# Two attention phases on one core: regrouping the order of TensorE's work within each step

## The edit

In each step the loop now issues up to three scores, then all items of the step, then the fourth score, and last the weighing of the values. Before, a share of the items stood behind each score, and the weighing behind the second score (behind the first where E is 1). With E = 1 the new order is score, items, weighing. Instructions, operands, buffers and waits are otherwise the same.

```diff
                 items = list(beside.get(s, ()))
-                for e in range(E):
+
+                for e in range(min(3, E)):
                     if 0 <= s < NS * GG:
                         score(s, e)
-                    if e == min(1, E - 1) and 0 <= s - PVLAG < NS * GG:
-                        weigh(s - PVLAG)
-                    take = (len(items) + E - 1 - e) // (E - e)
-                    for item in items[:take]:
-                        kind, g, c, pair = item
-                        if kind == "scores":
-                            if g not in loaded:
-                                loaded.add(g)
-                                pe.wait_ge(stk_loaded[g % NPAR], 16 * N_LOAD * (g // NPAR + 1))
-                            score_max(g, c, pair, bank[item])
-                        else:
-                            transposes(kind, g, c, bank[item])
-                    items = items[take:]
+                for kind, g, c, pair in items:
+                    if kind == "scores":
+                        if g not in loaded:
+                            loaded.add(g)
+                            pe.wait_ge(stk_loaded[g % NPAR], 16 * N_LOAD * (g // NPAR + 1))
+                        score_max(g, c, pair, bank[kind, g, c, pair])
+                    else:
+                        transposes(kind, g, c, bank[kind, g, c, pair])
+                for e in range(min(3, E), E):
+                    if 0 <= s < NS * GG:
+                        score(s, e)
+                if 0 <= s - PVLAG < NS * GG:
+                    weigh(s - PVLAG)
```

## The computation

```python
# first layer: 16 heads of 16, keys and queries in blocks of 32 that attend only to themselves
scores = jnp.einsum('bghqd,bghkd->bghqk', q, k) / head_dim ** 0.5
w = jax.nn.softmax(scores, axis=-1)
return jnp.einsum('bghqk,bghkd->bghqd', w, v)
# second layer: B=2, T=2048, 16 heads of 16, causal
scores = jnp.einsum('bqhd,bkhd->bhqk', q, k) / jnp.sqrt(jnp.float32(D))
scores = jnp.where(causal, scores, jnp.float32(-1e+30))
p = jax.nn.softmax(scores, axis=-1)
y = jnp.einsum('bhqk,bkhd->bqhd', p, v).reshape(B, T, C)
```

## Baseline

| | |
|---|---|
| timed runs | 2241.18 us median (2238.77 to 2243.62) |
| profiled execution | span 2239.4 us |
| TensorE matmul busy | 1813.8 us, 81% |
| VectorE busy | 1231.4 us, 55% |
| ScalarE busy | 993.0 us, 44% |
| block-local attention | about 210 to 450 us of the span |
| causal attention | about 700 to 1680 us of the span |
| in it, first to last weighing of the values | 781.7 to 1674.0 us |

### Profiler output for the unedited kernel

The page is one execution under the profiler, slowest core; times in us unless marked ns, Lnnn a source line. Parts: engine busy times, 40 slices in busy tenths (PEclk is TensorE's granted clock), DMA queues, the critical chain, the costliest instruction groups (busy, mean ns, idle before and its releaser), DMA issues. The chain is left out here.

```text
span 2239.4 us, 33438 instructions
## 1 busy us (share of the span) xinstructions
PE 1813.8 (81%) x12012; PEld 858.1 (38%) x12012; DVE 1231.4 (55%) x2659; ACT 993.0 (44%) x1989; POOL 372.4 (17%) x381
## 2 busy tenths in 40 slices
PE   6945777716773699999999999999988539999998
PEld 4632333403442132323232323232327526666665
DVE  5724434248871987888787878787806302112221
ACT  3531333413452166666676767676673301111111
POOL 3661000034566000000000000000000230000000
PEclk9977999958896599999999999999998569999999
DMA  3359788360435521607050404040007451111110
GB/s 126 114 129 132 95 107 117 38 185 11 150 132 131 74 81 19 158 14 154 7 94 4 65 4 64 4 65 4 8 6 236 135 105 36 34 36 36 35 36 18
DMA packets 183269, 167.72 MB, mean 75 GB/s; under 512 B 97825, under 2 KB 156961, under 8 KB 182082
## 3 DMA queue, kind: packets, MB, share of 16 engines
q1 hardware_dynamic: 172866, 149.73, 32.2%
q0 software_dynamic: 8080, 13.14, 2.5%
q10 hardware_dynamic: 2160, 2.70, 0.4%
HBM read 101.52 MB, written 64.39 MB: 74 GB/s over the span
## 5 line engine op out<-in xcount | busy, mean ns | idle before, releaser
L687 DVE TENSOR_REDUCE mxTB<-PS 128x1 f32<-128x512 f32 (+3 forms) x1280 | 693.3, 603 | 187.0 <-PE PS L765 93.9
L660 ACT ACTIVATE PRTB<-PS 128x512 f32<-128x512 f32 (+3 forms) x1280 | 608.4, 537 | 277.0 <-PE PS L810 156.3
L810 PE MATMUL PS<-stkTB 128*128 128x512 bf16 (+7 forms) x1280 | 379.9, 353 | 4.3 <-ACT PRTB L660 3.6
L839 PE MATMUL PS<-PRTB,V 128*17 128x512 f32 (+3 forms) x2560 | 296.0, 534 | 31.6 <-ACT OTTB L668 31.6
L759 PE MATMUL PS<-stkTB 64*128 64x512 bf16 (+3 forms) x1280 | 237.0, 367 | 39.9 <-DVE mxTB L687 20.3
L1231 PE MATMUL PS<-WV,xTD 128*128 x560 | 249.0, 598 | 0.9 <-DVE xTD L1183 0.9
L759 PEld LDWEIGHTS PS<-stkTB 64*128 64x128 bf16 x1280 | 61.8, 93 | 337.0 <-DVE mxTB L687 230.2
L1201 DVE TENSOR_TENSOR uD<-sgD,PS 128x1024 f32<-128x1024 f32 x35 | 42.7, 1221 | 258.7 <-PE PS L1231 258.7
L810 PEld LDWEIGHTS PS<-stkTB 97*128 97x128 bf16 (+1 forms) x1280 | 112.5, 97 | 181.8 <-ACT PRTB L660 125.0
L1231 PEld LDWEIGHTS PS<-WV,xTD 128*128 128x128 f32 x560 | 104.9, 192 | 120.1 <-issue 120.0
L691 DVE TENSOR_REDUCE mxTA<-PS 128x4 f32<-128x512 f32 x128 | 81.8, 687 | 113.9 <-PE PS L774 111.2
(11 more groups left out here) (166 smaller groups left out, 2238.4 us busy)
## 6 DMA issues: line engine op xcount, KB each, us to landing
stkTA<-ptA_dram SPq DMA_DIRECT2D x192, 128.0 KB, 11.1
stkTB<-ptB_dram SPq DMA_DIRECT2D x192, 128.0 KB, 9.8
ptA_dram<-PBPA SPq DMA_DIRECT2D x8, 1536.0 KB, 6.2
ptB_dram<-PBPB SPq DMA_DIRECT2D x8, 1536.0 KB, 6.0
xs_dram<-ZRTB SPq DMA_DIRECT2D x5, 1795.5 KB, 19.4
xsD<-xs_dram SPq DMA_DIRECT2D x35, 256.5 KB, 2.7
WV<-wv_dram SPq DMA_DIRECT2D x4, 2048.0 KB, 12.0
XPA<-x_dram SPq DMA_DIRECT2D x8, 512.0 KB, 9.6
```

The source lines that it names most:

```text
L660: act.activation(PR[:, n % NP, off:QC], pS[n % 3][:, off:QC], ACT.Exp).then_inc(e_done, 1)
L687: dve.reduce_max(mx[:, par, TC * (2 * p + x) + i, k:k + 1], s[:, 0:w], AX.X).then_inc(m_got, 1)
L810: last = pe.matmul(o[:, off:QC], stk[rows, g % NPAR, 1, e, kt * P:(kt + 1) * P], stk[rows, g % NPAR, 0, e, c * QC + off:(c + 1) * QC], sta ...
L839: last = pe.matmul(o, V[:, NT * b + kt, HG * hg + j, :], pr, start=first, stop=end)
```

## Expected

The prediction took TensorE to bound the causal phase, with only order, waits and overlap able to pay. Its terms summed as 2241 - 25 - 5 - 5 + 15 = 2221 us; it predicted 2222 us, range 2202 to 2247.

## Measured

The kernel now needs 1.3% more time.

The kernel became slower: 2271.77 us (2269.21 to 2279.08) against 2241.22 us for the kernel before beside it, a ratio of 1.0128 with a 95% interval of 1.0098 to 1.0157. The profiled executions have spans of 2267.5 and 2239.4 us, so 28.1 us are to be found.

The account below looks back on a forecast made before the run.

Parts of the forecast that it names:

- The step that failed: Causal phase: bunched pairs wait for banks, steps with a third item stall TensorE 0.3 to 0.6 us; some 60, 15 us charged.
- The prediction's way to be slower: Bunching starves VectorE behind the weighing and TensorE before its banks: 48 us against 30 gained, 2259 us; chance of slower 0.21.
- Wide steps at VectorE's rhythm, about 2.7 us: A second pair must wait for its two banks, so wide steps take about 2.7 us, as before.
- The wait of the weighing for ScalarE's copy of the value bank, 25 us back in the causal phase: Causal phase: a score and all items ahead of the weighing hide exponential and copy; about 25 us of 31.6 back.
- 5 us back in the block-local phase: Block-local phase: of the weighing's 39.3 us wait for the copy, 5 us come back, part being covered by loads.
- Fewer changes of the array's shape, 5 us: Steps with two pairs off the diagonal save one change of about 0.11 us, two diagonal pairs add one; 5 us gained.

Follow-up runs that it names:

- short maxima: Kernel before with causal maxima over each bank's first 128 columns, exponentials' input scaled by 1/1024: 2206.06 us; in the new order 2192.66, with late weighing alone 2194.72.

## Review

### Why the prediction was wrong

**Main cause.** A step of the causal phase has four scores, one weighing of the values, and up to four items: mostly pairs of score matmuls whose maxima VectorE takes, in some steps a transpose. The change puts all items of a step in a row behind the third score. A pair needs two of four banks and a transpose one, so from the third item on the row asks for more banks than there are, and TensorE stands still until VectorE has emptied those of the first item. The score, exponential and weighing behind it are late, and afterwards VectorE has nothing to do during the weighing and the next scores (1.58 us behind the step of 5.31 us at 1299 us). The 109 pairs that came third or fourth among their step's items waited 67 us and the 237 second ones 19 us, where all waits before a pair of maxima had come to 17 us. Bunching the items alone made the kernel 72 us slower (2308.59 against 2236.24 us); keeping everything else of the change but never more than two items in a row made it 22 us faster (2213.94 us).

**The step that failed** is the charge for this. The prediction named the mechanism, but charged 15 us for it: some 60 steps with a third item, 0.3 to 0.6 us each, which by its own numbers is 18 to 36 us. Measured were 70 us more of waiting before maxima. There were 73 such steps between the first and the last weighing, and they waited 0.92 us each: a third item 0.74 us on average (54 us for 73), a fourth another 0.37 us (13 us for 36). Two things fill these steps. On the diagonal narrow pairs crowd three or four into one step, and a narrow third pair waits for both maxima of a wide first one, 0.95 us in the step at 1299 us; 36 steps of pairs alone waited 42 us. In the other 37 a transpose stands among the items; they waited 25 us.

**The prediction's way to be slower** had the sign and not the place. It was 0.15 us lost in each of 320 steps, 48 us, and so 2259 us. The 172 steps with two items became 23 us faster in all, and the 73 with three or four 53 us slower.

**Wide steps at VectorE's rhythm, about 2.7 us**: right. Successive steps with two wide pairs stood 2.60 and 2.75 us apart.

**The wait of the weighing for ScalarE's copy of the value bank, 25 us back in the causal phase**: right and a little more. This is the wait before the first weighing of each new 512 queries. It fell from 31.6 to 0.2 us in the list of waits. With the items bunched but the weighing left in its old place it stayed, at 38.2 us, and that kernel was 41 us slower than the change (72 against 31 us over the kernel before).

**5 us back in the block-local phase**: not shown. The wait fell from 39.3 to 30.4 us, and from first to last weighing that phase took 234.1 in place of 239.1 us. But with only the items of the causal phase bunched, which leaves the block-local order as it was before, it took 232.3 us, and with the weighing alone moved, which gives it the changed order, 237.4 us: single profiles differ by as much as the gain. Nor did it reach the next phase: at the first weighing of the causal phase the two kernels stood at 781.6 and 781.7 us.

**Fewer changes of the array's shape, 5 us**: right in kind, 12 us in size, since 126 were saved at about 0.09 us. The Trainium skill, "TensorEngine Tiling (Array Packing)", section Key Properties, says that a change of tiling mode drains TensorE. The trace agrees as far as a cost goes: a score of 512 columns takes 0.22 us ahead of another and 0.31 us ahead of a pair in half rows. That the array drains meanwhile, no run here shows.

The sum of the causal phase by what was measured, in rounded terms: 892.3 - 34 (weighing) + 70 (maxima) - 12 (shape) + 6 (the clock, below) - 4 (less waiting before the transposes of the maxima) = 918.3 us, the measured length. The prediction had no term for the clock.

Moving the weighing to the end of the step without bunching gained nothing (2239.87 against 2236.24 us): what its wait gave back, 31 us, went into 16 us more of waiting before maxima and 219 more changes of shape, about 20 us. The place between the second score and a pair had cost no change of its own.

### What to carry to other kernels

Before work for a shared ring of buffers is put together, count how many buffers the longest group asks for at once, in the worst step and not in the mean one: here a mean of two pairs fitted four banks, and the 36 steps of four items took 4.8 us on average in place of 3.8. Count everything that takes a buffer, the occasional transpose too. An engine that runs in program order should have work of its own between requests for the same ring; a cap of two in a row turned 31 us lost into 22 us gained. And where the array is used in several shapes, count the changes in each order: at 0.09 us each, 219 more took about 20 us of a gain of 31 us.

### What the runs showed of the hardware

The clock of TensorE fell in the middle of the phase in both kernels that bunch all items and take full maxima. The kernel after had four such stretches of about 3.4 us; one of them, with what lies ahead of it (columns as for the stretches above, the granted clock third from the end):

```profile
1183.40:1185.40 2.00, 1.36 (x13) 0.61 (x17) 1.75 (x9) 0.16 (x1) 0.00 (x0) 1.00 0.00 0
1185.40:1188.80 3.40, 3.40 (x17) 0.84 (x9) 0.35 (x2) 1.74 (x4) 0.00 (x0) 0.50 0.00 0
```

Just before, TensorE had stood idle twice, and then the weighing ran long:

```profile
1183.50 0.23 PE L759 MATMUL PS<-stkTB 64*128 64x128 bf16 x2 [0.95 <-DVE mxTB L687]
...
1184.48 0.28 PE L759 MATMUL PS<-stkTB 64*128 64x256 bf16 x2 [0.54 <-DVE mxTB L687]
...
1185.13 1.68 PE L839 MATMUL PS<-PRTB,V 128*17 128x512 f32 x8
```

The weighing took 1.68 us in place of 1.05; the granted clock behind its start is 0.5, that is 1.2 GHz in place of 2.4. The kernel with only the items bunched had four such stretches as well; the kernel before, and those with the cap of two items, with only the weighing moved, or with short maxima, had none between 790 us and the phase's last weighing.

The phase has seven steps with the same four pairs and the same two idle times of 0.95 and 0.54 us. The clock fell at the end of four of them, and at the other three, that at 1299 us among them, it stayed at 2.4 GHz; so these idle times alone do not decide it, and what does is not shown. The others give the price. From first score to first score such a step and the one behind it took 5.31 + 4.12 = 9.43 us at 1299 us, without a fall, and 5.94 + 5.02 = 10.96 us at 1181 us, with one: 1.5 us more. The other three falls cost the same within 0.1 us. All four cost about 6 us, a part of what bunching cost.

The Trainium skill, "TensorE: Matmul & The Clock Gate", section "A second HAM failure mode: psum-queue depth-cycling", tells of a kernel whose brief idle times between groups of matmuls made the clock swing between the two levels; four falls behind idle times of 0.95 and 0.54 us agree with that, the three steps without a fall leave it open when it happens.
